# Moving three small joined pairs behind the large ones, between stretches of nine packed tiles

## The diff under test

The pairs (26, 30), (25, 29) and (24, 28), of two chunks each, leave the beginning of the list of pairs; 13 pairs (`BIG`) stay ahead of the packed tiles. The packed tiles are cut into four stretches of nine; after each of the first three, its four banks are drained on their own and one of the small pairs follows. The packed tiles use a ring of 12 places of `w_raw` in place of 20, and the late pairs lie in places 12 to 19. The small groups that stood between the first pairs go into the head, which now has 35 units. The builds' places and the times of the gathers of the packed tiles are set anew. The loads of a late pair are issued in the middle of the stretch ahead of it. GpSimd's first steps change their order.

```diff
--- before.py
+++ after.py
@@ -173,12 +173,18 @@
     loads: tuple = ()
 
 
-JOINED = [(26, 30), (25, 29), (24, 28), (20, 27), (19, 23), (18, 22), (13, 17), (12, 16), (14, 21), (11, 15),
-          (9, 10), (7, 8),
-          (6, 5), (4, 3), (2, 1), (0, -1)]
+JOINED = [(20, 27), (19, 23), (18, 22), (13, 17), (12, 16), (14, 21), (11, 15),
+          (9, 10), (7, 8), (6, 5), (4, 3), (2, 1), (0, -1)]
+
+BIG = len(JOINED)
+JOINED += [(26, 30), (25, 29), (24, 28)]
 CAP = 2 * CHUNKS
 LAST = 6
-RINGS = RAW - CHUNKS + 2
+
+RINGS = 12
+LATE_AT = {"B11": 12, "B12": 14, "B21": 16, "B22": 18}
+LATE_EXTRA = [RAW - 1]
+NORM_AT = 20
 
 
 def chunks_of(q):
@@ -192,8 +198,8 @@
 SMALL = [(g, 1, tiles_of(g)) for g in range(GROUPS - 1, -1, -1) if g not in ALONE]
 _alone = [(g, ALONE[g], tiles_of(g)) for g in (-1, *range(GROUPS)) if g in ALONE and ALONE[g] <= tiles_of(g)]
 
-BETWEEN = dict(enumerate(SMALL[5:8] + [h for h in _alone if h[1] <= CAP]))
-HEAD = SMALL[:5] + SMALL[8:] + [h for h in _alone if h[1] > CAP]
+BETWEEN = {2: h for h in _alone if h[1] <= CAP}
+HEAD = SMALL + [h for h in _alone if h[1] > CAP]
 ALONE_GROUPS = len(HEAD)
 
 UNITS, LOADS, DRAINS, ADDS = [], [], [], []
@@ -264,19 +270,21 @@
 SUM = {}
 LAST_PAIR = {}
 PAIR_FIRST = []
-for _q, (_i, _k) in enumerate(JOINED):
+def joined_pair(_q):
+    global _regions, _t_count
+    _i, _k = JOINED[_q]
     _c = chunks_of(_q)
     _extra = min(tiles_of(_i), CAP) - 2 * _c
     SUM[_q] = D + 1 + _q
     PAIR_FIRST.append(len(UNITS))
-    _shift = 3 * (_q % 2) if _c == 2 else 0
-    if _q and chunks_of(_q - 1) > 2:
+    _shift = 3 if _c == 2 else 0
+    if 0 < _q < BIG and chunks_of(_q - 1) > 2:
         _regions = {"B11": _regions["B22"], "B12": _regions["B21"], "B21": _regions["B11"], "B22": _regions["B12"]}
-    _at = {kind: base + _shift for kind, base in _regions.items()}
+    _at = {kind: base + _shift for kind, base in _regions.items()} if _q < BIG else LATE_AT
     _load = {}
     for _kind, _g in (("B11", _i), ("B12", _k), ("B21", _i), ("B22", _k)):
         _load[_kind] = add_load(_kind, range(_at[_kind], _at[_kind] + _c), group=_g, chunks=_c)
-    _places = [CHUNKS * (n + 1) - 1 for n in range(_extra)]
+    _places = [CHUNKS * (n + 1) - 1 for n in range(_extra)] if _q < BIG else LATE_EXTRA[:_extra]
     if _extra:
         _load["E"] = add_load("E", _places, group=_i, e=2 * _c + _extra, n=_extra)
     _last = {}
@@ -299,7 +307,7 @@
             if _what in ("P6", "P7", "P3") and _at0 == 0:
                 UNITS[_u].bank_free = tuple(_bank_drain[b] for b in UNITS[_u].banks)
             _last[_what] = _u
-        if _q == len(JOINED) - 1:
+        if _q == BIG - 1:
             LAST_PAIR[_what] = len(UNITS)
 
         for _of, _done, _half, _col in (("P1", "P1", 0, _i), ("P5", "P5", 1, _k), ("P6", "P6", 0, _k),
@@ -336,23 +344,33 @@
         _slot_lo[_s], _slot_t[_s] = _last["P2"] + 1, _t_count
     for _s in _places:
         _slot_lo[_s] = _last["E"] + 1
+
+
+for _q in range(BIG):
+    joined_pair(_q)
     if _q in BETWEEN:
         _g, _lo, _hi = BETWEEN[_q]
-        _slots = [CHUNKS * n + 2 for n in range(_hi - _lo + 1)] if _lo == 1 else [RAW - 1]
-        plain_group(len(HEAD) + _q, _g, _lo, _hi, _slots, 4)
+        plain_group(len(HEAD) + _q, _g, _lo, _hi, [RAW - 1], 4)
 PAIR_END = len(UNITS)
 
 
+
+STRETCH = PACKS // (len(JOINED) - BIG + 1)
 FINAL_BANK = 0
-_final_banks = tuple(range(FINAL_BANK, FINAL_BANK + BT))
+PACK_UNIT = {}
 for _n in range(PACKS):
     _s = _n % RINGS
+    _stretch, _within = divmod(_n, STRETCH)
+    _bank = FINAL_BANK if _stretch == len(JOINED) - BIG else BT
+    PACK_UNIT[_n] = len(UNITS)
     _load0 = add_load(f"K{_n % 8}", [_s], pack=_n)
-    _u = add_unit("pack", _load0, _s, 1, pack=_n, banks=_final_banks, opens=_n == 0)
+    _u = add_unit("pack", _load0, _s, 1, pack=_n, banks=tuple(range(_bank, _bank + BT)), opens=_within == 0)
     _slot_lo[_s] = _u + 1
-PACK_UNIT = {n: PAIR_END + n for n in range(PACKS)}
+    if _within == STRETCH - 1 and _bank != FINAL_BANK:
+        for _m in range(BT):
+            add_drain(_u, _bank + _m, _m, ONE)
+        joined_pair(BIG + _stretch)
 N_UNITS = len(UNITS)
-FIRST_SUMS = len(DRAINS)
 
 
 PACK_COUNT = {}
@@ -375,26 +393,27 @@
 CHUNK_ORDER = [1, 2, 8, 7, 3, 4, 5, 6]
 TILE_ORDER = [e for c in CHUNK_ORDER for e in ((2 * c, 2 * c - 1) if c > CHUNKS else (2 * c - 1, 2 * c))]
 S_ORDER = [c for c in CHUNK_ORDER if c <= CHUNKS]
-BUILDS = [("first", 1), ("first", 2), ("S", 1), ("K", 2), ("S", 2)] + [("T", PT - n) for n in range(4)]
+BUILDS = [("first", 1), ("first", 2), ("K", 2), ("S", 1), ("S", 2)] + [("T", PT - n) for n in range(4)]
 for _c in S_ORDER[2:]:
     BUILDS += [("K", _c), ("S", _c)]
 BUILDS += [("two", n) for n in range(TWOS)]
 BUILT = {b: n + 1 for n, b in enumerate(BUILDS)}
 
-PACK_TIME = {9 + n: range(6 * n, 6 * n + 6) for n in range(PACKS // 6)}
-
-
-BUILD_AT = {("S", 1): 4, ("K", 2): 6, ("S", 2): 8,
-            ("T", PT): 9, ("T", PT - 1): 10, ("T", PT - 2): 11, ("T", PT - 3): 12,
-            ("K", 3): 16, ("S", 3): 18, ("K", 4): 21, ("S", 4): 23, ("K", 5): 25,
-            ("S", 5): PAIR_FIRST[1] + 4, ("K", 6): PAIR_FIRST[2] + 4, ("S", 6): PAIR_FIRST[3] + 4}
+PACK_TIME = {6 + n: range(6 * n, 6 * n + 6) for n in range(PACKS // 6)}
+
+
+BUILD_AT = {("K", 2): 7, ("S", 1): 9, ("S", 2): 12,
+            ("T", PT): 15, ("T", PT - 1): 16, ("T", PT - 2): 17, ("T", PT - 3): 18,
+            ("K", 3): 21, ("S", 3): 23, ("K", 4): 26, ("S", 4): 28, ("K", 5): 31,
+            ("S", 5): ALONE_END + 2, ("K", 6): ALONE_END + 5, ("S", 6): ALONE_END + 8}
 for _n in range(TWOS):
-    BUILD_AT["two", _n] = PAIR_FIRST[-1] + 11 + 2 * _n if _n < CHUNKS // 2 else PACK_UNIT[2 * _n] - 5
+    BUILD_AT["two", _n] = PAIR_FIRST[BIG - 1] + 11 + 2 * _n if _n < CHUNKS // 2 else PACK_UNIT[2 * _n] - 5
 BUILDS_BEFORE = {}
 for _b in BUILDS[SELECTED:]:
     BUILDS_BEFORE.setdefault(BUILD_AT[_b], []).append(_b)
 
-TWO_PLACES = [(c, at, used) for at, used in ((0, "P1"), (4, "P6"), (6, "P7"), (2, "P4")) for c in range(0, CHUNKS, 2)]
+
+TWO_PLACES = [(c, at, used) for at, used in ((0, "P1"), (4, "P6"), (6, "P7"), (2, "P4")) for c in (2, 4) if (c, at) != (2, 2)]
 
 
 def built_for(unit):
@@ -670,7 +689,7 @@
             sp.dma_start(bias, b.to_broadcast([P, OUT])).then_inc(acc_in, 16)
             for f in range(GATHER, PT):
                 gather(f)
-            for q in range(len(JOINED)):
+            for q in range(BIG):
                 for n in later_loads[q]:
                     load(n)
                 for n in PACK_TIME.get(q, ()):
@@ -679,6 +698,9 @@
                 load_two(d)
             d = TWO_SLOTS
             for n in range(PACKS):
+                if n % STRETCH == STRETCH // 2 and BIG + n // STRETCH < len(JOINED):
+                    for k in later_loads[BIG + n // STRETCH]:
+                        load(k)
 
                 while d < TWOS and BUILD_AT["two", d - TWO_SLOTS] + 4 <= PACK_UNIT[n]:
                     load_two(d)
@@ -688,7 +710,7 @@
                 load_two(d)
                 d += 1
             sp.wait_ge(lo_ready, PAIR_END)
-            for dst, src in ((w_raw[:, RINGS, :], gamma), (w_raw[:, RINGS + 1, :], beta)):
+            for dst, src in ((w_raw[:, NORM_AT, :], gamma), (w_raw[:, NORM_AT + 1, :], beta)):
                 sp.dma_start(dst, src.to_broadcast([P, OUT])).then_inc(norm_in, 16)
             for m in range(BT):
                 sp.wait_ge(relu_done, m + 1)
@@ -757,10 +779,12 @@
                 store(f + 1)
 
             nc.gpsimd.memset(scale[:, :, ONE:ONE + 1], 1.0).then_inc(scales_ready, 1)
+            multiply(2)
+            multiply(3)
+            for f in range(4):
+                store(f)
             sums_of(1)
-            store(0)
-            store(1)
-            tiles_and_sums(2)
+            sums_of(2)
             pool.wait_ge(scales_ready, 1)
             pool.wait_ge(x_in, 16)
             for q, (i, k) in enumerate(JOINED):
@@ -933,7 +957,7 @@
                 after(nc.vector.bn_stats(stats[:, m, :], h))
                 after(nc.vector.bn_aggr(mean_var[:, m, :], stats[:, m, :]))
                 nc.vector.tensor_scalar(veps, mean_var[:, m, 1:2], EPS, None, ALU.add).then_inc(veps_ready, 1)
-                after(nc.vector.scalar_tensor_tensor(out=o, in0=h, scalar=mean_var[:, m, 0:1], in1=w_raw[:, RINGS, :],
+                after(nc.vector.scalar_tensor_tensor(out=o, in0=h, scalar=mean_var[:, m, 0:1], in1=w_raw[:, NORM_AT, :],
                                                      op0=ALU.subtract, op1=ALU.mult))
 
                 dve.wait_ge(root_ready, m + 1)
@@ -941,7 +965,7 @@
                 after(nc.vector.scalar_tensor_tensor(out=yy, in0=y, scalar=veps, in1=y, op0=ALU.mult, op1=ALU.mult))
                 after(nc.vector.tensor_scalar(c, yy, -0.5, 1.5, ALU.mult, ALU.add))
                 after(nc.vector.tensor_tensor(rstd, y, c, ALU.mult))
-                nc.vector.scalar_tensor_tensor(out=o, in0=o, scalar=rstd, in1=w_raw[:, RINGS + 1, :],
```

(1 more changed line is left out.)

## What the kernel has to compute

```python
pairs = combinations(range(64), 2); trips = combinations(range(64), 3)
pw = x[:, pairs[:, 0]] * x[:, pairs[:, 1]]
tp = x[:, trips[:, 0]] * x[:, trips[:, 1]] * x[:, trips[:, 2]]
feats = jnp.concatenate([x, pw, tp], axis=1)
h = feats @ W + b
hn = (h - mean(h)) * rsqrt(var(h) + 1e-5) * gamma + beta
out = relu(hn)
```

## Baseline

| what | value |
|---|---|
| median of 3 runs (lowest to highest) | 891.21 us (890.15 to 891.65) |
| profiled execution: time, span | 890.28 us, 888.5 us |
| TensorE (PE) matmuls busy | 861.9 us, 97%, x3734 |
| VectorE (DVE) busy | 744.1 us, 84%, x832 |
| ScalarE (ACT) busy | 321.7 us, 36%, x374 |
| GpSimd (POOL) busy | 129.4 us, 15%, x149 |
| DMA | 141.41 MB, mean 159 GB/s |
| mean granted TensorE clock | 0.995 of full speed |

### One profiled run, no edit

How to read it: one execution, slowest core, us unless ns; L and a number is a source line. 1 busy time by engine, 2 the same in 40 slices (tenths; PEclk the granted TensorE clock), 3 DMA queues, 4 the chain that set the end, 5 groups by cost and what they waited for, 6 DMA issues and landing times.

```text
span 888.5 us, 10553 instructions
## 1 busy us (share of the span) xinstructions
PE 861.9 (97%) x3734; PEld 703.1 (79%) x3734; DVE 744.1 (84%) x832; ACT 321.7 (36%) x374; POOL 129.4 (15%) x149
## 2 busy tenths in 40 slices
PE   7799899999999999999999999999999999999996
PEld 4677687787888888888887878888888888888885
DVE  4788989988999988879899897998998988965426
ACT  3333233422333433333333333334333435445321
POOL 3746003000000000003140040500404100000000
PEclk9999999999999999999999999999999999999998
DMA  8885531350135141429492845828449271359701
GB/s 232 246 251 151 190 122 56 131 190 13 36 119 196 54 154 36 142 94 293 179 297 83 267 147 209 277 83 287 139 177 291 92 271 50 119 186 274 186 1 47
DMA packets 74686, 141.41 MB, mean 159 GB/s; under 512 B 9305, under 2 KB 9305, under 8 KB 74633
## 3 DMA queue, kind: packets, MB, share of 16 engines
q1 hardware_dynamic: 66889, 120.22, 42.5%
q0 software_dynamic: 4144, 13.57, 4.0%
q10 hardware_dynamic: 3600, 6.95, 2.6%
HBM read 126.09 MB, written 14.61 MB: 158 GB/s over the span
## 4 chain that ended last, share of the span: by engine, by line
PE 81%; DVE 10%; issue 4%; POOL 2%; DMA 1%; SPq 1%; ACT 0%; DVEq 0%; ACTq 0%; POOLq 0%
PE psum L959 27%; PE psum L961 27%; PE psum L960 27%; DVE acc L893 4%; DVE w_lo L866 3%; DVE w_raw L883 2%; DMA right<-x_t 1%; SPq L643 1%; PE psum L952 1%; DVE a_lo L859 0%; DMA w_raw<-sel 0%; ACT w_hi L826 0%; POOL sums L744 0%; POOL prod L731 0%; POOL scale L768 0%
## 5 line engine op out<-in xcount | busy, mean ns | idle before, releaser
L959 PE MATMUL psum<-w_hi,a_hi 128*128 128x512 f32 x1242 | 487.2, 392 | 15.2 <-DVE w_lo L866 13.4
L960 PE MATMUL psum<-w_lo,a_hi 128*128 128x512 f32 x1242 | 485.0, 391 | 0.0
L961 PE MATMUL psum<-w_hi,a_lo 128*128 128x512 f32 x1242 | 484.9, 390 | 0.0
L826 ACT CAST w_hi<-w_raw 128x1024 fp32r<-128x1024 f32 (+1 forms) x328 | 285.3, 888 | 505.4 <-DVE w_raw L883 279.2
L866 DVE TENSOR_TENSOR w_lo<-w_raw,w_hi 128x1024 fp32r<-128x1024 f32 (+1 forms) x328 | 353.1, 1093 | 52.6 <-ACT w_hi L826 51.6
L959 PEld LDWEIGHTS psum<-w_hi,a_hi 128*128 128x128 f32 x1242 | 234.2, 189 | 73.2 <-DVE w_lo L866 22.4
L961 PEld LDWEIGHTS psum<-w_hi,a_lo 128*128 128x128 f32 x1242 | 234.1, 188 | 49.0
L960 PEld LDWEIGHTS psum<-w_lo,a_hi 128*128 128x128 f32 x1242 | 234.1, 188 | 48.3
L893 DVE SCALAR_TENSOR_TENSOR acc<-psum,scale,acc 128x512 f32<-128x512 f32 x284 | 198.3, 743 | 68.6 <-PE psum L961 68.5
L883 DVE TENSOR_TENSOR w_raw<-w_raw 128x1024 f32<-128x1024 f32 (+1 forms) x136 | 167.4, 1231 | 0.9 <-DMA w_raw<-w 0.4
L731 POOL TENSOR_TENSOR prod<-left,right 128x512 f32<-128x512 f32 (+1 forms) x50 | 71.6, 1438 | 468.9 <-DMA right<-p_list 458.7
(11 more groups left out here) (34 smaller groups left out, 71.9 us busy)
## 6 DMA issues: line engine op xcount, KB each, us to landing
w_raw<-w SPq DMA_DIRECT2D x16, 1536.0 KB, 8.7
w_raw<-w SPq DMA_DIRECT2D x17, 768.0 KB, 5.8
w_raw<-w SPq DMA_DIRECT2D x12, 1024.0 KB, 6.5
w_raw<-w SPq DMA_DIRECT2D x8, 1280.0 KB, 7.0
w_raw<-w SPq DMA_DIRECT2D x18, 512.0 KB, 7.9
q_list<-prod POOLq DMA_DIRECT2D x35, 256.0 KB, 3.8
left<-q_list SPq DMA_DIRECT2D x9, 512.0 KB, 5.3
p_list<-prod POOLq DMA_DIRECT2D x16, 256.0 KB, 3.9
```

Of the source, the lines that this page charges most:

```text
L826: nc.scalar.copy(w_hi[0:rows, unit.ring:unit.ring + unit.width, :], w_raw[0:rows, unit.raw:unit.raw + unit.width, :]).then_inc(hi_ready, 1)
L959: nc.tensor.matmul(psum[:, bank, :], hi, wh, start=start, stop=False, skip_group_check=True)
L960: nc.tensor.matmul(psum[:, bank, :], hi, wl, start=False, stop=False, skip_group_check=True)
L961: return nc.tensor.matmul(psum[:, bank, :], lo, wh, start=False, stop=stop, skip_group_check=True)
```

## A guess before measuring

TensorE's matmul rate was taken to set the time almost everywhere, so only waits could be won or lost. From 891.2 us, 4 (head) and 3 (entry) came off and 1.5 (end) was added: about 885.7 us, range 881 to 891.

## Timing with the edit

Change in run time: +0.25%.

The changed kernel takes 892.69 us (median of 20 runs, 890.16 to 895.60) against 890.68 us (20 runs, 889.73 to 892.07) of the kernel before, run beside it: a ratio of 1.0025, 95% interval 1.0016 to 1.0034. It is slower, by 2.0 us; faster by 5.5 us was forecast.

What follows compares the result with a forecast made beforehand.

Steps and rivals of the forecast that it cites:

- TensorE's 0.227 us per matmul sets the time: Almost everywhere: matmuls at 0.226 us each set the time; the change can only win back losses, 16.2 us in all.
- A late product tile held up ScalarE in the head: 15 to 60 us: ScalarE sat 4.38 us before this build; moving it from unit 9 to 15 gives 4 us back.
- The first pair meets three builds of its own: Entry of the first pair, 87 to 160 us: most of the entry loss returns, 3 us back of 8.2.
- three entries and exits: At the end, with twelve more drains on an engine with slack: about 0.5 us each, 1.5 us in all.
- The way to slower: Late pairs' loads queue ahead of packs; 4 us short three times, head giving 7: about 897 us; slower given 0.14.

## Review

### Why the prediction was wrong

Forecast: 885.7 us, 5.5 us faster. Measured: 892.69 against 890.68 us, 2.0 us slower. The profiled executions are 3.1 us apart at their last matmuls.

- **TensorE's 0.227 us per matmul sets the time, so only waits can change it.** Right: 3,734 matmuls in both, and all of the difference lies in gaps and in stretches at the lower clock.
- **A late product tile held up ScalarE in the head, and moving its build gives 4 us back.** A build is a step in which ScalarE and VectorE make a tile of `a_hi` and `a_lo`. The mechanism is there: TensorE's gap of 3.45 us behind this build is gone. The size was too small: matmul 300 starts 7.3 us earlier, as gaps of 1.75 and 1.35 us that the sum left in place are gone too. No run changed the head alone.
- **The first pair meets three builds of its own, so only 3 of 8.2 us come back.** This step failed. It counted the builds as work on a full VectorE and did not ask what each must wait for. The first of them may begin only when TensorE has finished the whole head, and ScalarE meets it before the first cast of the pair. It idled 16.8 us and TensorE stood 4.1 us; behind this gap and a second one of 2.0 us the granted clock was 0.50 and 0.67 over 3 us. From matmul 300 to 500 the changed kernel lost 3.5 us against the kernel before instead of winning 3 or so. With the three builds put back to places behind the first pair it won 3.5 us there, with one gap of 1.9 us and a full clock.
- **At the end three entries and exits cost 1.5 us.** This step failed by more: the end cost 9.0 us. 2.9 us of them came from a place that the forecast passed over: with fewer places for the packed products the third of their builds waits for P6, a product of the last large pair, and ScalarE stood 7.1 us with the weight casts behind it. The other 6.1 us lie in the three late pairs. The sum took VectorE's slack of the whole packed stretch (45.89 of 93 us busy) as if a pair could use it; but a pair is done within some 20 us, and around the second of them VectorE was busy for 25.00 of 25 us, with its splits, additions, drains and the builds for packed tiles.
- **The way to slower: loads of a pair in one queue ahead of the packs, 4 us short three times.** The kernel is slower, but not by this way. At the one place where TensorE stood behind such a load it lost 0.6 us, and 1.1 us with both builds moved. With both builds moved and the pair's loads issued three packed tiles later, the median stayed (886.93 against 886.11 us).

The main cause of the measured outcome is the place of two builds in ScalarE's order: one that waits for the end of the head, and the third for packed tiles. With the first put back behind the first pair (together with two others that hardly waited), and the other 4 units later, the kernel took 886.11 us, a ratio of 0.9945 (0.9932 to 0.9958) to the kernel before where the change as made had 1.0025. With only the first edit it took 890.95 us, with only the second 889.83. How the 6.6 us between 892.69 and 886.11 divide between the two these medians do not settle. In the traces the second edit gives 2.9 us from matmul 2900 to 3000, the same in every kernel that has it, and the first 1.5 to 3.9 us from matmul 300 to 1000.

That 886.11 us lies so near the forecast of 885.7 is luck: two misses cancel. In the traces of the kernel with both edits and of the kernel before, the head gave 8.4 us where 4 were forecast, the entry of the first pair 3.4 where it was 3, and from matmul 3000 on 6.7 us were lost where it was 1.5.

The move that gives the change its name neither wins nor loses. With the small pairs in front again, the new head and both build edits kept, the kernel took 886.25 us, against 886.11 with the pairs at the end. What the end has in VectorE slack is lost again at each late pair, and the gain comes from the rest of the change. Its trace has it from the head: with the pairs in front, matmul 300 starts 7.8 us earlier than in the kernel before and the last one 3.5 us earlier.

That VectorE's work limits the late pairs is shown for a good half of their loss, and in traces only. With half of their additions left out (and with them a part of the computation), 2.7 of the 4.5 us lost from matmul 3000 to 3200 and from 3300 to 3732 were gone, in stretches that five other kernels with late pairs repeat within 0.05 us. The time, 884.88 us (interval of the ratio 0.9915 to 0.9950), overlaps the 0.9932 to 0.9958 of the kernel with all additions; in the trace 2.4 us were lost behind a late load in between.

### What to carry to other kernels

Before moving an instruction on an engine that works in program order, write down what it must wait for, and what stands behind it in the same order: an engine that is busy a third of the time (ScalarE here, 36%) can still stop all others by one wait of 7 to 17 us. Slack is to be counted over the length of the piece that is moved, not over the stretch it is moved to. And where a change has several parts, lay two traces beside each other by the number of matmuls done: the losses then show as steps, and each can be undone alone.

### What the runs showed of the hardware

VectorE's operations with two inputs in SBUF took twice as long while GpSimd multiplied. VectorE, then GpSimd, in the kernel after:

```profile
341.92 2.31 DVE L907 TENSOR_TENSOR w_raw<-w_raw 128x1024 f32<-128x1024 f32 x1
344.15 2.31 DVE L890 TENSOR_TENSOR w_lo<-w_raw,w_hi 128x1024 fp32r<-128x1024 f32 x1
```

```profile
341.81 1.33 POOL L753 TENSOR_TENSOR prod<-left,right 128x512 f32<-128x512 f32 x1
...
344.04 1.34 POOL L753 TENSOR_TENSOR prod<-left,right 128x512 f32<-128x512 f32 x1
```

2.31 us stand against 1.22 us for the same operations elsewhere, and TensorE lost 1.75 us at 351 us, behind four of them. The Trainium skill, "SBUF — State Buffer" (section "Who interferes with whom"), says that a VectorE instruction with two SBUF inputs contends with a GpSimd instruction that reads SBUF. The trace agrees: the extra 1.1 us is about one GpSimd multiply of 1.3 us. These gaps differ in place and size from one kernel's execution to another's (0.7 to 2.1 us each around matmuls 1430, 1640 and 1862) though no edit touched them, which can be a part of the scatter of 5 to 6 us.

A short gap could cost the clock as well: behind the gap of 1.96 us at 125.7 us the granted clock was 0.67 over the next 3 us (10 matmuls in the row instead of 15), while in the kernel with three builds put back behind the first pair a gap of 1.94 us in the same place was followed by a full clock. The first had stood 4.09 us still 9 us earlier, the second had not. In the kernel before a gap of 2.10 us at 104.7 us was followed by a granted clock of 0.52 over 3 us (9 matmuls), with gaps of 0.57 and 0.79 us 8 to 12 us earlier. What tells these cases apart no run here shows.
